# A two-layer graph network on one core: TensorE's tile loop 40 instructions later, the adjacency in half-chunk loads, the queries stored once

## The chip, the cores and the metric

The kernel runs on 1 core of a Trainium2 chip. The time is device microseconds of one execution. Three runs of the kernel before took 3124.57, 3149.95 and 3151.66 us; the median is 3149.95 us. The profiled execution took 3156.8 us, of which 3155.1 us are the span from its first to its last instruction.

## The reference

4096 nodes with 256 features, a dense 4096 x 4096 adjacency of zeros and ones, 8 heads of 64. Everything is float32.

```
q, k, v = x @ Wqs[h], x @ Wks[h], x @ Wvs[h]          # per head h, 4096 x 64
scores  = q @ k.T * 64 ** -0.5 + 0.01 * eye - 1e16 * (1 - max(adj, eye))
x = layernorm(x + sum_h softmax(scores) @ v @ Wo[h])
deg = sum(adj, axis=1) + 1e-5
x = layernorm(x + relu((adj / deg) @ x @ W_neigh.T + b_neigh + x @ W_self.T + b_self))
```

## The kernel before, in words

The program is written by hand for each engine, in five blocks (L259 ff.): SyncE issues every DMA, GpSimd makes the mask and low halves, TensorE (PE) multiplies, ScalarE and VectorE empty the banks. All order comes from semaphores; no scheduler moves anything. Each engine runs its own program, with its own loop over the tiles.

**Float32 by halves.** Most matmuls run on float16. A float32 value is split into a high and a low half, which are two stationary or two moving operands.

**The start (to about 210 us).** x is transposed, then four pairs of heads are projected to queries, four to keys, then the values. ScalarE writes the high half of a pair into `stage` (L832), VectorE the low half (L1022, L1025). `stage` has two buffers, so pair p waits for the DMAs of pair p-2 (`pair_out`, L829 f.). The 64 query DMAs (L299) take stage to `q_tiles` in DRAM; each head's 64 rows are written once. Because the scores need the queries on partitions 0 to 63 and again on 64 to 127 (against the high and the low half of the keys in `kstack`), SyncE then waits for all of them (L308), copies the whole of `q_tiles` onto its second half within DRAM (L311), waits for that (`q_doubled`, L313), loads the first tile's queries (L305), and only then issues the 16 key DMAs from stage to `kstack` (L321).

**The tiles (about 210 to 2800 us).** 32 tiles of 128 queries, 8 heads each, so 256 heads; the last pass and the first stand outside the loops. For a head, TensorE computes scores of 128 x 4096 in four chunks of 1024 (L619), VectorE adds the mask and takes the maximum (L1062), ScalarE takes the exponential (L855). The probabilities, 32 blocks of 128 x 128, must be transposed before they meet the values: 12 blocks by TensorE (L637), 16 blocks (chunks 2 and 3) by four DMA transposes into `crossT` (L341, L345, high and low), 4 blocks by one into `halfT` (L351). The high plane of chunk 2 is made by ScalarE (L862), that of chunk 3 by GpSimd (L505), the low planes by GpSimd (L511, L517). Then TensorE multiplies with the values: L648 for its own blocks, L665 for `crossT`, L657 for `halfT`. TensorE is on head g's values while the scores of head g+2 are made. Once a tile, L674 and L682 turn and project the attention of the tile before. In TensorE's tile loop (L720) a pass is straight code for 8 heads: 748 matmuls, 748 weight loads and 109 register, wait and branch instructions, 1605 in all. The second layer has a loop of its own (L811) with 274 instructions a pass.

**Planes that come free.** `high_plane[0]` exists once. ScalarE may overwrite it for the next head (L862) when both transposes of chunk 2 of the head before have landed (`crossed[0]`).

**The mask.** The adjacency rows of the next tile are loaded in four pieces of 128 x 1024 into three places in `landing` (L284), and GpSimd turns each to `addmask` (L491) in the slots of heads 5 and 6; in the slot of head 4 it makes the diagonal block (L471 to L483). SyncE's slot of head h issues the five transposes of head h+1, and pieces between or after them: piece 3 in slot 5 between the two pairs of transposes, piece 0 (of the tile after the next) in slot 7, piece 1 in slot 0, piece 2 in slot 1. It also loads each half of the next tile's queries in slots 3 and 7 (L305).

Of the kernel before, what the change touches and what calls it, by code (L numbers as in the profile page):

```python
# [5 lines left out]
P = 128  # L6
# [15 lines left out]
def gnn_two_layers(nc, x, adj, Wks, Wqs, Wvs, Wo, W_neigh, b_neigh, W_self, b_self, out):  # L22
# [38 lines left out]

    q_tiles = nc.dram_tensor("q_tiles", [T, 2, 2 * KD, 2, HH, P], F16, kind="Internal").ap()

    with ExitStack() as ctx:
# [3 lines left out]
        def sem(name):  # L68
            return ctx.enter_context(nc.semaphore(name))
# [133 lines left out]
        pair_out = [sem(f"pair_out_{i}") for i in range(2)]  # L203
        q_doubled, q_loaded = sem("q_doubled"), [sem(f"q_loaded_{i}") for i in range(2)]

# [58 lines left out]
        def _(sp):  # L264
# [17 lines left out]

            def load_piece(t, c):
                sp.dma_start(landing[:, c % 3, :], adj_rows[t][:, c * CHUNK:(c + 1) * CHUNK]).then_inc(piece_loaded[c], 16)  # L284

# [4 lines left out]
            for c in range(NC):  # L290
                if c == 3:
                    sp.wait_ge(mask_ready, 1)
                load_piece(0, c)
            for j in range(PAIRS):
                sp.wait_ge(kv_lo, (j + 1) * NS)
                tiles = slice(j * T // 4, (j + 1) * T // 4)
                for h in range(H):
                    for s in range(2):
                        sp.dma_start(q_tiles[tiles, h // HH, 0:KD, s, h % HH, :].rearrange("t k n -> k t n"),  # L299
                                     stage[(h % 2) * KD:(h % 2 + 1) * KD, j % 2, s,  # L300
                                           (h // 2) * CHUNK:(h // 2 + 1) * CHUNK].rearrange(
                                               "k (t n) -> k t n", n=P)).then_inc(pair_out[j % 2], 16)

            def load_q(t, part):
                sp.dma_start(q_sb[:, part].rearrange("p s h n -> p (s h n)"),  # L305
                             q_tiles[t, part].rearrange("k s h n -> k (s h n)")).then_inc(q_loaded[part], 16)

            for i in range(2):  # L308
                sp.wait_ge(pair_out[i], OUT_COUNT[2])
            for part in range(2):  # L310
                sp.dma_start(q_tiles[:, part, KD:2 * KD].rearrange("t k s h n -> t (k s h n)"),  # L311
                             q_tiles[:, part, 0:KD].rearrange("t k s h n -> t (k s h n)")).then_inc(q_doubled, 16)
            sp.wait_ge(q_doubled, 32)  # L313
            for part in range(2):
                load_q(0, part)

            for j in range(PAIRS):
                for s, ready in enumerate((kv_hi, kv_lo)):
                    sp.wait_ge(ready, (PAIRS + j + 1) * NS)
                    for e in range(2):  # L320
                        sp.dma_start(kstack[s * KD:(s + 1) * KD, 2 * j + e, :],  # L321
                                     stage[e * KD:(e + 1) * KD, j % 2, s, :]).then_inc(pair_out[j % 2], 16)

            sp.wait_ge(kv_filled, 2 * PAIRS * NS + T)
            for half in range(2):
                sp.dma_start(wo[half * KD:(half + 1) * KD], Wo.rearrange("(j e) k o -> e k j o", e=2)[half]
                             ).then_inc(wo_loaded, 16)

            def next_piece(t, c):

                if c == 3:
                    wait_apart(sp, mask_ready, t * NC + 1)
                else:
                    wait_apart(sp, mask_ready, (t - 1) * NC + (4 if c == 0 else MASK_COUNT[c]))
                load_piece(t, c)

# [30 lines left out]
            def slot(t, h):  # L367
                g1, h1, _ = head(t, h, 1)
                in_tiles = later(t, 0)
                more = in_tiles and (not isinstance(t, int) or t + 1 < T)  # L370
                if live(g1):
                    cross_high(g1, 1)
                    cross_low(g1, h1, 1)
                if h == 5 and more:
                    next_piece(t + 1, 3)
                if live(g1):
                    cross_high(g1, 0)
                    cross_low(g1, h1, 0)
                    cross_half(g1, h1)
                if h == 7 and in_tiles and (not isinstance(t, int) or t + 2 < T):  # L380
                    next_piece(t + 2, 0)
                if h == 0 and more:
                    next_piece(t + 1, 1)
                if h == 1 and more:
                    next_piece(t + 1, 2)
                if h == 2 and more:
                    wait_apart(sp, mask_ready, (t + 1) * NC)
                    load_diagonal(t + 1)
                if h == 3 and later(t, 1):
                    store_tile(t - 1)  # L390
                if h == 4 and later(t, 1):
                    next_x(t - 1)
                if h == 3 and more:
                    next_q(t, 0)
                if h == 7 and more:
                    next_q(t, 1)

            next_piece(1, 0)
            slot(-1, H - 1)
# [60 lines left out]
        def _(pool):  # L460
# [25 lines left out]
            def write_mask(t, c, diagonal):  # L486
                wait_apart(pool, piece_loaded[c], 16 * t + 16)
                if later(t, 1):
# [67 lines left out]
        def _(pe):  # L556
            pe.wait_ge(const_ready, 1)

# [53 lines left out]
            def scores(g, h, t, c):  # L612
                if c == 0 and h % HH == 0:
                    pe.wait_ge(q_loaded[h // HH], 16 * (t + 1))
                if later(g, 1) or c >= 2:
# [672 lines left out]
```

## Time and profile before

| | before |
|---|---|
| median of three runs | 3149.95 us |
| profiled execution | 3156.8 us |
| its span | 3155.1 us |
| PE busy | 2869.7 us (91%) |
| ACT busy | 2290.8 us (73%) |
| DVE busy | 2112.0 us (67%) |
| POOL busy | 1845.4 us (58%) |
| mean granted TensorE clock | 0.952 |

The busy time of an engine says how much work it has, not who sets the end. The page's slices show the same picture through the whole tile phase, so one tile pass can stand for the others; the waits before PE's instructions and the granted clock then say where its time goes. "issue" in the profile's answers is idle time for which no semaphore is the cause.

### The profile page before, as it was taken

The page shows a single profiled execution, that of the slowest core. Times are in us where ns is not written, and L with a number is a line of the kernel's source. Part 1 is how long each engine was busy: PE and PEld are TensorE (multiplying, and loading weights), DVE is VectorE, ACT ScalarE, POOL GpSimd, SP SyncE. Part 2 cuts the span into 40 slices and gives each one's busy share as a digit, 9 for nine tenths or more (in the row PEclk, how much of TensorE's full clock was granted, in tenths as well). Part 3 has the DMA queues.
Part 4 walks back from the last instruction along what each step waited for, and adds up shares of the span by engine and source line. Part 5 has one row for each costly group of instructions (what it writes and reads, how often), then busy time and mean ns, then how long its engine had stood idle before and what let it go on. Part 6 is the DMA issues. An engine that isn't in the chain of part 4 may idle for free.

```text
span 3155.1 us, 84187 instructions
## 1 busy us (share of the span) xinstructions
PE 2869.7 (91%) x26632; PEld 2043.8 (65%) x26632; DVE 2112.0 (67%) x4551; ACT 2290.8 (73%) x3970; POOL 1845.4 (58%) x1350
## 2 busy tenths in 40 slices
PE   8799888998899999988899998898889988989999
PEld 4347666666667766666666666666666666755555
DVE  3267676777777777776777777776767776755555
ACT  3258777777777777777788777777777777855664
POOL 0027676777777777767667777766767776720000
PEclk9899999999999999999999999999999999999999
DMA  7939999999999999999999999999999999973764
GB/s 191 236 66 181 159 164 163 169 165 169 167 168 165 166 170 172 171 170 165 164 171 170 168 169 165 166 168 163 166 165 168 169 169 166 161 206 148 268 244 171
DMA packets 1453863, 542.75 MB, mean 172 GB/s; under 512 B 1397872, under 2 KB 1423728, under 8 KB 1448304
## 3 DMA queue, kind: packets, MB, share of 16 engines
q1 hardware_dynamic: 1453552, 537.85, 89.5%
q8 instruction: 287, 4.70, 0.6%
q14 instruction: 24, 0.20, 0.0%
HBM read 176.95 MB, written 25.17 MB: 64 GB/s over the span
## 4 chain that ended last, share of the span: by engine, by line
PE 56%; SPq 16%; issue 11%; DMA 9%; POOL 5%; ACT 2%; DVE 0%; POOLq 0%; ACTq 0%; DVEq 0%
PE banks L619 17%; PE banks L665 8%; DMA crossT<-prob 7%; PE banks L788 7%; PE banks L637 7%; PE banks L648 6%; SPq L341 5%; SPq L345 5%; POOL prob L511 3%; PE banks L574 2%; SPq L351 2%; PE banks L657 2%; PE banks L777 2%; PE banks L682 2%; ACT prob L855 2%
## 5 line engine op out<-in xcount | busy, mean ns | idle before, releaser
L1062 DVE CUSTOM_DVE_ANT_0 prob<-banks,addmask 128x1024 f32<-128x1024 f32 x1024 | 1249.0, 1220 | 582.0 <-PE banks L619 407.1
L511 POOL TENSOR_TENSOR prob<-prob,flank 128x1024 f16<-128x1024 f32 x512 | 1087.9, 2138 | 164.6 <-ACT flank L862 136.1
L855 ACT ACTIVATE prob<-prob,neg_max 128x1024 f32<-128x1024 f32 x1024 | 1166.0, 1141 | 7.2 <-DVE neg_max L1069 7.2
L619 PE MATMUL banks<-kstack,q_sb 128*128 128x512 f16 x4096 | 1072.4, 397 | 63.3 <-issue 60.3
L619 PEld LDWEIGHTS banks<-kstack,q_sb 128*128 128x128 f16 x4096 | 392.1, 101 | 417.8 <-issue 126.4
L665 PE MATMUL banks<-vstack,crossT 128*128 128x128 f16 x8192 | 554.3, 222 | 85.0 <-DMA crossT<-prob 84.8
L874 ACT ACTIVATE probT<-banks 128x512 f16<-128x512 f32 x768 | 451.7, 588 | 226.6 <-PE banks L637 208.2
L505 POOL CAST flank<-prob 128x1024 f16<-128x1024 f32 x256 | 265.3, 1036 | 593.2 <-ACT prob L855 569.8
L1074 DVE TENSOR_TENSOR probT<-banks,probT 128x512 f16<-128x512 f32 x768 | 523.9, 682 | 112.3 <-ACT probT L874 103.5
L665 PEld LDWEIGHTS banks<-vstack,crossT 128*128 128x128 f16 x8192 | 488.0, 99 | 96.2 <-DMA crossT<-prob 95.6
L637 PE MATMUL banks<-ident,prob 128*128 128x128 f32 x3072 | 451.8, 283 | 95.1 <-issue 88.5
L648 PEld LDWEIGHTS banks<-vstack,probT 128*128 128x128 f16 x6144 | 419.4, 100 | 131.4 <-issue 8.8
L648 PE MATMUL banks<-vstack,probT 128*128 128x128 f16 x6144 | 480.3, 222 | 1.8 <-DVE probT L1074 1.8
L637 PEld LDWEIGHTS banks<-ident,prob 128*128 128x128 f32 x3072 | 362.1, 145 | 169.5 <-issue 106.3
L862 ACT ACTIVATE flank<-prob 128x1024 f16<-128x1024 f32 x256 | 270.4, 1056 | 187.8 <-DMA crossT<-prob 186.5
L517 POOL TENSOR_TENSOR prob<-prob 128x512 f16<-128x512 f32 x256 | 296.7, 1159 | 137.1 <-ACT prob L869 136.6
L788 PE MATMUL banks<-vstack 128*128 128x512 f16 x1024 | 241.2, 379 | 0.0
L855 ACT ACTIVATION_READ_ACCUMULATOR prob<-prob,neg_max 128x1 f32 x1024 | 197.0, 192 | 0.0
L880 ACT ACTIVATE row_low<-banks,inv_sum 128x64 f32<-128x64 f32 x256 | 78.6, 307 | 120.6 <-PE banks L657 118.9
L869 ACT ACTIVATE prob<-prob 128x512 f16<-128x512 f32 x256 | 158.3, 618 | 0.0
L657 PE MATMUL banks<-vstack,halfT 128*128 128x128 f16 x2048 | 158.1, 221 | 0.0
L788 PEld LDWEIGHTS banks<-vstack 128*128 128x128 f16 x1024 | 95.0, 98 | 91.6
(88 smaller groups left out, 1862.2 us busy)
## 6 DMA issues: line engine op xcount, KB each, us to landing
flank<-in_adj_dram SPq DMA_DIRECT2D x128, 512.0 KB, 4.5
addmask<-in_adj_dram SPq DMA_DIRECT2D x16, 2048.0 KB, 7.7
flank<-in_adj_dram SPq DMA_DIRECT2D x16, 2048.0 KB, 9.3
q_sb<-q_tiles SPq DMA_DIRECT2D x64, 256.0 KB, 3.1
q_tiles<-vstack SPq DMA_DIRECT2D x64, 128.0 KB, 2.5
kstack<-vstack SPq DMA_DIRECT2D x16, 512.0 KB, 8.9
crossT<-flank SPq DMA_TRANSPOSE x512, 3.5
crossT<-prob SPq DMA_TRANSPOSE x512, 3.4
```

The source lines that it names most:

```text
L511: pool.tensor_tensor(low_plane(h, i), prob[:, h % 2, first:first + CHUNK], high_plane[:, i, :], ALU.subtract).then_inc(plane_low_ready[i], 1)
L517: pool.tensor_tensor(planes[:, 1, :], prob[:, h % 2, HALF * SUB:(HALF + 1) * SUB], planes[:, 0, :], ALU.subtract).then_inc(half_low_ready, 1)
L619: mm = pe.matmul(score_ps[c % 2][:, b, :], q_sb[:, h // HH, part, h % HH, :], kstack[:, h, c * CHUNK + b * SUB:c * CHUNK + (b + 1) * SUB], ...
L637: mm = pe.transpose(bank_of(k)[:, b * P:(b + 1) * P], prob[:, h % 2, m * P:(m + 1) * P], ident[:, :])
L648: mm = pe.matmul(av_ps, probT[:, k, b, part, :], vstack[:, h, TURNED[k] * BS + b, :], start=(k == 0 and b == 0 and part == 0), stop=False)
L665: mm = pe.matmul(av_ps, crossT[:, i, part, b, :], vstack[:, h, CROSS[i] * CB + b, :], start=False, stop=False)
L788: mm = pe.matmul(banks[:, 4 + i, :], adjT[i][:, m * P:(m + 1) * P], gsplit[:, m].rearrange("p s d -> p (s d)"), start=(m == 0), stop=(m == ...
L855: act.activation(cols, cols, ACT.Exp, bias=neg_max[:, h % 2:h % 2 + 1], accum_out=chunk_sum[:, h % 2, c:c + 1]).then_inc(exp_ready, 1)
L862: act.activation(high_plane[:, 0, :], prob[:, h % 2, 2 * CHUNK:3 * CHUNK], ACT.Copy).then_inc(plane_high_ready[0], 1)
L874: act.activation(probT[:, k, :, 0, :], bank_of(k).rearrange("p (b q) -> p b q", b=BS), ACT.Copy).then_inc(hi_ready, 1)
L1062: dve.tensor_tensor_reduce(prob[:, h % 2, cols], score_ps[c % 2].rearrange("p b n -> p (b n)"), addmask[:, cols], 1.0, LOWEST, ALU.add, AL ...
L1074: dve.tensor_tensor(probT[:, k, :, 1, :], bank_of(k).rearrange("p (b q) -> p b q", b=BS), probT[:, k, :, 0, :], ALU.subtract).then_inc(lo_ ...
```

## The change

Three things are changed.

1. Ahead of TensorE's program stand 81 waits on `const_ready` where there was one. The built program has 40 instructions more there, since two waits share an instruction. Nothing else on TensorE is changed, so its tile loop begins 40 instructions later in its program, and all that follows too.
2. A piece of the adjacency is loaded as two halves of 128 x 512: eight loads for each tile, at most two in a head's slot. The slots are given in the diff; (3, 1) now stands after the transposes of slot 5, and pieces 0 to 2 are spread over slots 7, 0, 1, 2 and 4. GpSimd waits for both halves.
3. `q_tiles` holds the queries once. The copy within DRAM and its wait are gone; each load of queries is two DMAs of 64 partitions from the same DRAM rows. The first tile's queries are loaded after the keys' DMAs.

```diff
-    q_tiles = nc.dram_tensor("q_tiles", [T, 2, 2 * KD, 2, HH, P], F16, kind="Internal").ap()
+    q_tiles = nc.dram_tensor("q_tiles", [T, 2, KD, 2, HH, P], F16, kind="Internal").ap()
...
-            def load_piece(t, c):
-                sp.dma_start(landing[:, c % 3, :], adj_rows[t][:, c * CHUNK:(c + 1) * CHUNK]).then_inc(piece_loaded[c], 16)
+            def load_piece(t, c, half):
+                cols = slice(half * SUB, (half + 1) * SUB)
+                sp.dma_start(landing[:, c % 3, cols], adj_rows[t][:, c * CHUNK + half * SUB:c * CHUNK + (half + 1) * SUB]
+                             ).then_inc(piece_loaded[c], 16)
...
             def load_q(t, part):
-                sp.dma_start(q_sb[:, part].rearrange("p s h n -> p (s h n)"),
-                             q_tiles[t, part].rearrange("k s h n -> k (s h n)")).then_inc(q_loaded[part], 16)
-
-            for i in range(2):
-                sp.wait_ge(pair_out[i], OUT_COUNT[2])
-            for part in range(2):
-                sp.dma_start(q_tiles[:, part, KD:2 * KD].rearrange("t k s h n -> t (k s h n)"),
-                             q_tiles[:, part, 0:KD].rearrange("t k s h n -> t (k s h n)")).then_inc(q_doubled, 16)
-            sp.wait_ge(q_doubled, 32)
-            for part in range(2):
-                load_q(0, part)
+
+                for e in range(2):
+                    sp.dma_start(q_sb[e * KD:(e + 1) * KD, part].rearrange("p s h n -> p (s h n)"),
+                                 q_tiles[t, part].rearrange("k s h n -> k (s h n)")).then_inc(q_loaded[part], 16)
...
+            for part in range(2):
+                for i in range(2):
+                    sp.wait_ge(pair_out[i], OUT_COUNT[2])
+                load_q(0, part)
+
...
                 if h == 5 and more:
-                    next_piece(t + 1, 3)
+                    next_piece(t + 1, 3, 0)
                 if live(g1):
                     cross_high(g1, 0)
                     cross_low(g1, h1, 0)
                     cross_half(g1, h1)
+                if h == 5 and more:
+                    next_piece(t + 1, 3, 1)
                 if h == 7 and in_tiles and (not isinstance(t, int) or t + 2 < T):
-                    next_piece(t + 2, 0)
+                    next_piece(t + 2, 0, 0)
                 if h == 0 and more:
-                    next_piece(t + 1, 1)
+                    if later(t, 1):
+                        next_piece(t + 1, 0, 1)
+                    next_piece(t + 1, 1, 0)
                 if h == 1 and more:
-                    next_piece(t + 1, 2)
+                    next_piece(t + 1, 1, 1)
+                if h == 2 and more:
+                    next_piece(t + 1, 2, 0)
+                if h == 4 and more:
+                    next_piece(t + 1, 2, 1)
...
-                wait_apart(pool, piece_loaded[c], 16 * t + 16)
+                wait_apart(pool, piece_loaded[c], 32 * t + 32)
...
-            pe.wait_ge(const_ready, 1)
+
+
+            for _ in range(81):
+                pe.wait_ge(const_ready, 1)
```

SyncE's program at the end of the query stores, before the change (rows of q_tiles<-vstack are L299, then the copy, the first loads of queries, the first key DMAs):

```order
L299 DMA q_tiles<-vstack 64x8x128 x15
L311 DMA q_tiles<-q_tiles 32x2x32768 [waits pair_out_1,pair_out_0]
L311 DMA q_tiles<-q_tiles 32x2x32768
L305 DMA q_sb<-q_tiles 128x1024 [waits q_doubled]
L305 DMA q_sb<-q_tiles 128x1024
L321 DMA kstack<-vstack 64x4096 [waits kv_hi]
L321 DMA kstack<-vstack 64x4096
```

and with it:

```order
L302 DMA q_tiles<-vstack 64x8x128 x15
L317 DMA kstack<-vstack 64x4096 [waits kv_hi]
L317 DMA kstack<-vstack 64x4096
...
L310 DMA q_sb<-q_tiles 64x1024 [waits pair_out_1,pair_out_0]
L310 DMA q_sb<-q_tiles 64x1024
```

The key DMAs follow the query stores at once; the first queries are loaded behind all 16 of them.

SyncE's program in the slot of head 5 (the transposes are head 6's), before the change:

```order
L341 DMA_TRANSPOSE crossT<-flank 128x8x128 [waits plane_high_ready_1,av_done]
L345 DMA_TRANSPOSE crossT<-prob 128x8x128 [waits plane_low_ready_1]
L284 DMA flank<-in_adj_dram 128x1024 [waits mask_ready]
L341 DMA_TRANSPOSE crossT<-flank 128x8x128 [waits plane_high_ready_0,av_done]
L345 DMA_TRANSPOSE crossT<-prob 128x8x128 [waits plane_low_ready_0]
L351 DMA_TRANSPOSE halfT<-prob 128x8x128 [waits half_low_ready,av_done]
```

and with it:

```order
L342 DMA_TRANSPOSE crossT<-flank 128x8x128 [waits plane_high_ready_1,av_done]
L346 DMA_TRANSPOSE crossT<-prob 128x8x128 [waits plane_low_ready_1]
L285 DMA flank<-in_adj_dram 128x512 [waits mask_ready]
L342 DMA_TRANSPOSE crossT<-flank 128x8x128 [waits plane_high_ready_0,av_done]
L346 DMA_TRANSPOSE crossT<-prob 128x8x128 [waits plane_low_ready_0]
L352 DMA_TRANSPOSE halfT<-prob 128x8x128 [waits half_low_ready,av_done]
L285 DMA flank<-in_adj_dram 128x512 [waits mask_ready]
```

Half of piece 3 has moved behind the slot's transposes.

The head of TensorE's tile loop, the same rows before and after (L720 is the loop in the kernel before; a MATMUL row stands for as many weight loads too):

```order
L720 ISA
L634 ISA
L637 MATMUL banks<-ident,prob 128x128 x4
L626 REGISTER_ALU
L634 REGISTER_ALU
L637 MATMUL banks<-ident,prob 128x128 x4
L616 ISA
L619 MATMUL banks<-kstack,q_sb 128x512 x8
```

Ahead of the first matmul of L619 stand 21 instructions: 5 of the sequencer, 8 matmuls and 8 weight loads. Their order is not changed; only their place in the program is.

## Rows read from the trace of the kernel before

**Rows 1.** The page: span, and PE's groups with their counts.
```profile
span 3155.1 us, 84187 instructions
...
L619 PE MATMUL banks<-kstack,q_sb 128*128 128x512 f16 x4096 | 1072.4, 397 | 63.3 <-issue 60.3
```

**Rows 2.** Waits of PE, 366 to 2725 us: waited for, us in total, times, longest.
```profile
PE banks L637 <- issue: 88.5, 29, 3.7
PE banks L665 <- DMA crossT<-prob: 74.5, 52, 3.6
PE banks L619 <- issue: 60.3, 29, 2.7
```

**Rows 3.** Timeline of PE across one loop end: start, us, line, count, idle before.
```profile
1588.27 0.61 PE L657 MATMUL banks<-vstack,halfT 128*128 128x128 f16 x8
1591.64 1.09 PE L637 MATMUL banks<-ident,prob 128*128 128x128 f32 x8 [2.77 <-issue]
1595.16 3.59 PE L619 MATMUL banks<-kstack,q_sb 128*128 128x512 f16 x8 [2.43 <-issue]
...
1605.36 0.61 PE L657 MATMUL banks<-vstack,halfT 128*128 128x128 f16 x8
...
1606.68 1.89 PE L619 MATMUL banks<-kstack,q_sb 128*128 128x512 f16 x8
```

**Rows 4.** The tile loop's own instructions: duration ns min/median/max, first and last start.
```profile
L720 PEldq COMPARE_BRANCH  x30: 83/4068/4822, 365.4 to 2724.1; - x30
L720 PEldq MOVE  x1: 29/29/29, 286.3 to 286.3; - x1
```

**Rows 5.** The second layer's loop, the same view.
```profile
L811 PEldq COMPARE_BRANCH  x14: 83/215/241, 2905.0 to 3131.0; - x14
```

**Rows 6.** DMA queues of three stretches: 0:366, 1588:1669, 2930:3130 (packets, MB, share).
```profile
q8 instruction: 16, 0.26, 0.3%
...
q8 instruction: 9, 0.15, 0.8%
...
q1 hardware_dynamic: 6595, 49.26, 66.6%
```

**Rows 7.** Windows: us, busy (instructions) of each engine, clock, DMA share, GB/s.
```profile
0.00:366.00 366.00, 326.01 (x1954) 191.41 (x1955) 188.93 (x354) 196.01 (x347) 127.38 (x103) 0.96 0.81 167
1588.00:1669.00 81.00, 73.35 (x760) 55.53 (x758) 58.30 (x125) 63.85 (x116) 58.14 (x43) 0.96 0.98 170
1588.00:1600.00 12.00, 6.80 (x42) 4.18 (x40) 4.48 (x11) 4.86 (x11) 5.02 (x4) 0.75 1.02 168
236.00:246.00 10.00, 8.28 (x90) 6.02 (x89) 6.74 (x16) 7.00 (x14) 6.47 (x4) 1.00 1.14 192
306.00:316.00 10.00, 10.00 (x105) 7.49 (x104) 7.71 (x18) 8.92 (x16) 7.16 (x5) 1.00 1.14 211
```

**Rows 8.** Timeline of PE after the loop's last pass: the first head outside it.
```profile
2724.82 0.61 PE L657 MATMUL banks<-vstack,halfT 128*128 128x128 f16 x8
...
2733.61 0.61 PE L657 MATMUL banks<-vstack,halfT 128*128 128x128 f16 x8
```

**Rows 9.** Waits, 286 to 366 us: the loop's first pass.
```profile
PE banks L665 <- DMA crossT<-prob: 5.9, 3, 4.1
```

**Rows 10.** Timeline of SyncE in slot 5 of a tile.
```profile
1650.19 0.34 SPq L284 DMA_DIRECT2D flank<-in_adj_dram  x1
1650.75 1.24 SPq L341 DMA_TRANSPOSE crossT<-flank  x1
1652.09 2.19 SPq L345 DMA_TRANSPOSE crossT<-prob  x1
1654.49 1.23 SPq L351 DMA_TRANSPOSE halfT<-prob  x1
```

**Rows 11.** Timelines of ScalarE and PE there, and of GpSimd's last mask piece.
```profile
1657.92 1.06 ACT L862 ACTIVATE flank<-prob 128x1024 f16<-128x1024 f32 x1 [2.52 <-DMA crossT<-prob]
...
1657.94 1.07 PE L665 MATMUL banks<-vstack,crossT 128*128 128x128 f16 x16 [1.46 <-DMA crossT<-prob]
...
1658.42 1.04 POOL L491 TENSOR_SCALAR addmask<-flank 128x1024 f32<-128x1024 f32 x1
```

**Rows 12.** DMA issues: count, KB each, median us from issue to landing.
```profile
flank<-in_adj_dram SPq DMA_DIRECT2D x128, 512.0 KB, 4.5
...
crossT<-prob SPq DMA_TRANSPOSE x512, 3.4
...
diag_mask<-in_adj_dram SPq DMA_DIRECT2D x32, 64.0 KB, 1.9
```

**Rows 13.** Timelines of SyncE, ScalarE and PE at the query copy.
```profile
87.49 1.30 SPq L311 DMA_DIRECT2D q_tiles<-q_tiles  x2
...
129.02 2.56 ACT L832 ACTIVATE vstack<-banks 128x512 f16<-128x512 f32 x5 [28.60 <-DMA kstack<-vstack]
...
130.39 2.08 PE L574 MATMUL banks<-prob,wreg 128*128 128x512 f32 x2 [16.88 <-DVE vstack L1025]
...
135.67 0.34 PEld L574 LDWEIGHTS banks<-prob,wreg 128*128 128x128 f32 x1 [0.52 <-issue]
136.50 0.19 PEld L574 LDWEIGHTS banks<-prob,wreg 128*128 128x128 f32 x1 [0.49 <-issue]
136.93 0.19 PEld L574 LDWEIGHTS banks<-prob,wreg 128*128 128x128 f32 x1 [0.24 <-issue]
```

**Rows 14.** Timeline of PE, its first matmuls.
```profile
6.91 3.52 PE L568 MATMUL banks<-ident,vstack 128*128 128x128 f32 x16 [6.91 <-DMA vstack<-in_x_dram]
```

More of the change, by code:

```diff
@@ L203, in gnn_two_layers @@
         pair_out = [sem(f"pair_out_{i}") for i in range(2)]
-        q_doubled, q_loaded = sem("q_doubled"), [sem(f"q_loaded_{i}") for i in range(2)]
+        q_loaded = [sem(f"q_loaded_{i}") for i in range(2)]
         scores_ready, masked_ready, neg_max_ready = (
@@ L292, in _ @@
                     sp.wait_ge(mask_ready, 1)
-                load_piece(0, c)
+                for half in range(2):
+                    load_piece(0, c, half)
             for j in range(PAIRS):
@@ L298, in _ @@
                     for s in range(2):
-                        sp.dma_start(q_tiles[tiles, h // HH, 0:KD, s, h % HH, :].rearrange("t k n -> k t n"),
+                        sp.dma_start(q_tiles[tiles, h // HH, :, s, h % HH, :].rearrange("t k n -> k t n"),
                                      stage[(h % 2) * KD:(h % 2 + 1) * KD, j % 2, s,
@@ L327, in _, with next_piece @@
                              ).then_inc(wo_loaded, 16)
-            def next_piece(t, c):
+            def next_piece(t, c, half):
                 if c == 3:
@@ L334, in next_piece @@
                     wait_apart(sp, mask_ready, (t - 1) * NC + (4 if c == 0 else MASK_COUNT[c]))
-                load_piece(t, c)
+                load_piece(t, c, half)
             def cross_high(g, i):
@@ L396, in slot @@
                     next_q(t, 1)
-            next_piece(1, 0)
+            for half in range(2):
+                next_piece(1, 0, half)
             slot(-1, H - 1)
@@ L613, in scores @@
                 if c == 0 and h % HH == 0:
-                    pe.wait_ge(q_loaded[h // HH], 16 * (t + 1))
+                    pe.wait_ge(q_loaded[h // HH], 32 * (t + 1))
                 if later(g, 1) or c >= 2:
```

## The prediction

> **What bounds the kernel now.** I read the page first: PE is busy for 91% of the span, and no other engine comes near [rows 1]. So I asked what PE waits for in the tile loop, 366 to 2725 us. Three rows hold all of it [rows 2]: 88.5 us of "issue" before L637 and 60.3 us of "issue" before L619, 29 times each, and 74.5 us for a DMA transpose (crossT) before L665. The loop's branch was taken 29 times between 365.4 and 2724.1 us [rows 4]: a pass takes (2724.1 - 365.4) / 29 = 81.3 us, and the two issue stalls come once a pass, 148.8 / 29 = 5.1 us.
>
> The timeline across one loop end shows the place [rows 3]. After head 7's last matmuls PE stands for 2.77 us, does the 8 matmuls of L637, stands for 2.43 us, and then runs L619 x8 in 3.59 us where the next head needs 1.89 us: TensorE's clock has fallen from its upper level (2.4 GHz) to the lower (1.2 GHz); over 1588 to 1600 us the granted share is 0.75 [rows 7]. From L657 to L657 this head takes 17.1 us. The first head behind the loop's exit, which has no jump before it, takes 2733.61 - 2724.82 = 8.8 us for the same work [rows 8]. The jump costs 8.3 us a pass; 5.1 us are idle time, some 3 us the low clock.
>
> The branch itself lasts 4.07 us (median), the second layer's 0.2 us [rows 4, 5]. The instruction queue says why [rows 6]: q8 fetches 9 packets in this pass, about one every 9 us, and none in the 200 us of the second layer's loop. To 366 us it fetched 16 packets of 0.26 / 16 MB = 16 KB, while PE ran 1954 + 1955 instructions [rows 7] and some 150 of its sequencer: about 256 instructions a packet. I call this a block.
>
> **The 40 instructions.** The second stall stands ahead of the loop's 22nd instruction, so a block ends there: the loop begins 21 instructions before the end of a block. A pass of 1605 then covers 21 + 6 x 256 + 48: parts of 8 blocks. With the next one, fetched ahead, that is 9, the number of packets seen. Begun 40 later, it starts 19 instructions into a block and covers 19 + 1605 = 6 x 256 + 88: 7 blocks, 8 with the one ahead.
>
> The second stall then goes in any case: behind the jump come 237 instructions of the same block, about 10 us of work, and a fetch takes about 3.5 (2.43 of idle and the 1.09 before it). The first goes only if the blocks are still there. The trace bounds how many are kept. In the second layer a pass of 274 instructions touches at least 2 blocks and one ahead and nothing is fetched again, so 3 stay [rows 5, 6]. Of 9, not one stays. So the store holds 3 to 8; a store that drops its oldest block misses all 9 even if it is short by one. I forecast that 8 fit, so that no block is fetched in the loop after its first pass; it is the likelier of the cases, not a sure one.
>
> The Trainium skill (Advanced Engine Details and Errata, "Sequencer Memory" and "ISA Cache") gives TensorE 128 KB in lines of 16 KB, which would be 8, but says there that there are only 2 lines; Runtime: NRT & Kernel Launch, "Instruction fetch mechanics", says that a taken branch out of a two-page window waits for a fetch. By two lines the first stall stays and the sum is that of rival A below. The trace disagrees with two: the second layer's loop runs through at least two blocks and a third that was fetched ahead, without a fetch.
>
> What is the pass without the jump's cost? 81.3 - 5.1 - 3.0 = 73.2 us. But the stall is also where the others catch up. The loop's first pass, which falls in from above without a jump, took 365.4 - 286.3 = 79.1 us [rows 4], with 5.9 us of waits for crossT [rows 9] where a usual pass has 74.5 / 29 = 2.6. So without a stall between 0 and 5.8 us come back. I take 3.6, somewhat above the middle: 13.8 MB pass through the DMA engines in a pass (170 GB/s x 81 us), which in 75 us needs 184 GB/s, and busy stretches of 10 us reach 192 and 211 [rows 7], so it fits with little room.
>
> The waits themselves stand ahead of work that starts only at 6.91 us, when x lands [rows 14]; the 40 more would have to take over 170 ns each to be felt, and I price them at nothing.
>
> **The pieces.** The wait for crossT is longest in head 6. SyncE issues piece 3 (512 KB) at 1650.19 and the low transpose of chunk 2 behind it at 1652.09, which takes 2.19 us to issue [rows 10]; it lands at about 1657.9, 5.8 us after its issue, where 3.4 is the median [rows 12]. ScalarE and PE both wait for that landing, 2.52 and 1.46 us [rows 11]. This is a ring: ScalarE's plane, GpSimd's low half, the transposes, the next head's plane. A load takes 1.9 us at 64 KB and 4.5 at 512 KB [rows 12], so half a piece should take about 3.0 and stand 1.3 us less in the way. I take 1.3 us, and 0.7 us for a low-clock stretch that follows the longer waits: -2.0 us a pass (bounds 0 and -3).
>
> Added are 4 more piece loads and 2 more query loads a pass, 0.34 us of SyncE each [rows 10], 2 us in eight slots of 8.3 us; they stand in front of the next head's transposes, whose lateness PE shows only in heads 5 and 6 of this pass. Without that cover they are the slow rival. The second half of piece 3 is now issued after L351, at about 1656 in these rows, and lands at 1659 to 1660; GpSimd takes it at 1658.42 [rows 11]. A wait of 0.6 to 2 us may appear there; it delays head 7's planes, and head 7 had no wait on PE. I price it at 0, bound 2 us.
>
> A pass comes to 73.2 + 3.6 - 2.0 = 74.8 us: 6.5 us less, over 29 passes **-189 us**. The tiles outside the loop's jumps are left alone.
>
> **The start.** The copy in DRAM is issued at 87.49 and SyncE goes on at 115.7; the key DMAs behind it come so late that ScalarE waits 28.60 us for a stage buffer, until 129.02 [rows 13]. PE has eight banks to run ahead in and stands for 16.88 us; then its weight loads come every 0.86 us instead of 0.43 until 136.5, 3 us lost to the low clock. Without the copy the first key DMAs go out at 88 and four of them need 129.0 - 116.6 = 12.4 us: they land at 100, when ScalarE asks for the buffer. So **-20 us** (17 to 22; not 28.6, since PE is the bound there). The queries' first loads now come behind the key DMAs, and are needed at the first scores, when the values' projection is over too. Next late there is the same wait at the values as before, for the last pair's keys.
>
> **Sum.** 3156.8 us (the profiled execution, 1.7 over its span) - 189 - 20 = 2948. The median of the runs is 6.9 below that execution: 2941. I say **2940 us**.
>
> **Rivals.**
> A: the store keeps fewer than 8 blocks; the first stall stays. Gone are 2.1 us a pass and perhaps 1.5 of low clock, and with the pieces' 2.0 a pass saves 5.6, 162 us in all with nothing given back, since there is still a stall to catch up in: 3156.8 - 162 - 20 - 7 = 2968. With no gain on clock and pieces it is 3070. For it: three blocks are all that the trace proves. Chance 0.20.
> B: all fetches go, but the DMA ring becomes the bound, as in the first pass. The pass is 78 us: 29 x 3.3 + 20 = 116 less: 3034. For it: the DMA share is 0.98 over a pass and above 1 in many stretches [rows 7]. Against: the loads are spread now. Chance 0.12.
> C: the block's edge isn't where I put it and both stalls stay. Then only the start and 1 to 2 us of pieces a pass come: about 3090. Against: 9 packets and the place of the second stall agree. Chance 0.06.
> D, slower: a load costs by its number, not by its bytes. Eight loads of about 3 us are 24 us of ring time a pass against four of 4.5, 18 us. If head 7's slack doesn't hold the late half of piece 3, GpSimd waits 2.4 us at every tile, PE follows, and each wait draws some 2.2 us of low clock after it. It decides once (3, 1) lands over 3 us after GpSimd asks for it. With both stalls in place: 29 x 4.6 = 133 more, 20 less at the start: 3263. Chance 0.04.
> The forecast has 0.58.
>
> **Range and chances.** The forecast's own range is 2875 to 3010 (a pass of 72.5 to 77.2 us). To 2865 on the low side and 3040 on the high side it takes in most of A and B and leaves out C, D and the tails, under 0.2. About 1% of 3150, 31 us, is what a measurement here tells from no change. All cases but D are faster by more: faster 0.94, within 1% 0.03, slower 0.03.
>
> **What would show it.** The q8 row: about 30 packets instead of 287 if 8 blocks fit; near 8 a pass if not. The rows "PE L637 <- issue" and "PE L619 <- issue" gone, or the second alone. L720's branch at 0.2 us or at 4. L657 to L657 over the loop end 8.8 us (forecast) or 12 to 14 (A). In head 6 a wait for crossT under 1.5 us; GpSimd's mask piece (L491) waiting for a DMA if the late half hurts. ScalarE's row of 28.6 us gone. The forecast is wrong if the branch stays long, or if waits for crossT grow beyond 5 us a pass.

## The result, and the profile after

The changed kernel takes 2833.7 us (median of 4 runs, 2832.5 to 2836.0), the kernel before beside it 3149.2 (3124.6 to 3151.7). The ratio is 0.900, with a 95% interval of 0.895 to 0.905: 10% faster. The prediction said 2940 with a range of 2865 to 3040. It had the direction and the cost of the jump, but the kernel is 106 us faster than that and lies below the range. The profiled execution took 2833.4 us, 323 less than that of before.

The page of the changed kernel (span; PE's busy time; the instruction queue), then the tile loop's own instructions (duration ns min/median/max, first and last start):

```profile
span 2831.5 us, 84892 instructions
...
PE 2756.0 (97%) x26632; PEld 1987.1 (70%) x26632; DVE 2094.5 (74%) x4551; ACT 2286.7 (81%) x3970; POOL 1843.5 (65%) x1350
...
q8 instruction: 27, 0.44, 0.1%
```

```profile
L733 PEldq COMPARE_BRANCH  x30: 76/208/251, 341.8 to 2400.2; - x30
L733 PEldq MOVE  x1: 29/29/29, 265.9 to 265.9; - x1
```

PE is busy for 97% of the span where it was 91%. The branch lasts 0.21 us where it lasted 4.07 [rows 4]. q8 fetched 27 packets in the whole kernel; before it fetched 9 in each pass [rows 6]. A pass is (2400.2 - 341.8) / 29 = 71.0 us, against 81.3.

PE's waits in the loop, 340 to 2420 us, and a window of one pass (us, busy and instructions of PE, PEld, DVE, ACT, POOL, granted clock, DMA share, GB/s):

```profile
PE banks L632 <- DVE chunk_max L1075: 25.3, 31, 1.6
PE banks L678 <- DMA crossT<-prob: 8.8, 27, 0.7
```

```profile
1500.00:1571.00 71.00, 69.93 (x751) 53.72 (x749) 57.69 (x125) 63.52 (x114) 57.82 (x43) 1.00 0.94 190
```

Both "issue" rows of [rows 2] are gone, 148.8 us, and the wait for crossT fell from 74.5 to 8.8. The clock is granted in full where it was 0.96 over a pass [rows 7]. A new wait has come, 25.3 us before L632 (the scores; L619 in the kernel before). PE over one loop end, at 1546.3:

```profile
1546.90 0.61 PE L670 MATMUL banks<-vstack,halfT 128*128 128x128 f16 x8
1547.35 1.04 PE L650 MATMUL banks<-ident,prob 128*128 128x128 f32 x8
1548.23 1.89 PE L632 MATMUL banks<-kstack,q_sb 128*128 128x512 f16 x8
...
1555.69 0.61 PE L670 MATMUL banks<-vstack,halfT 128*128 128x128 f16 x8
```

These are the instructions of [rows 3]. No idle time stands ahead of L650 (L637 before), and L632 x8 takes 1.89 us instead of 3.59. From L670 to L670 it is 8.79 us.

I measured the same distance for all eight heads of the 29 passes that follow a jump. The kernels are those of this study, sorted into passes whose branch was short ("hit") and those whose branch took over 1 us ("miss"). The first head includes the jump.

```
kernel              passes    h0     h1    h2    h3    h4    h5     h6    h7    pass
before              29 miss  16.86  10.13  8.34  8.34  8.35  8.96  11.86  8.50  81.33
changed             29 hit    8.80  10.13  8.34  8.34  8.34  8.34   8.91  9.81  71.01
e1_shift            29 hit    8.79  10.13  8.34  8.34  8.35  8.34   9.44  8.65  70.37
e2_pieces           15 hit    8.79  10.13  8.34  8.34  8.34  8.34   8.64  9.80  70.72
e2_pieces           14 miss  17.57  10.13  8.34  8.34  8.55  9.25  10.25  9.44  81.87
e4_noshift          13 hit    8.79  10.13  8.34  8.34  8.34  8.34   9.03  9.74  71.06
e4_noshift          16 miss  17.66  10.13  8.34  8.34  8.56  9.95  10.44  9.47  82.89
e_s20               29 miss  18.46  10.13  8.34  8.34  8.36  9.74  10.40  9.89  83.66
e_s215              19 hit    8.79  10.13  8.34  8.34  8.34  8.34   8.93  9.86  71.07
e_s215              10 miss  15.99  10.13  8.34  8.34  8.94  9.92   9.78  9.73  81.17
v2_front            29 hit    8.79  10.13  8.34  8.34  8.34  8.34   9.62  8.64  70.54
v3_front_noshift    29 miss  16.85  10.13  8.34  8.34  8.53  9.92  11.32  8.61  82.03
```

The first two rows are the result: 8.06 us a pass are gone at the jump, 0.62 in head 5, 2.95 in head 6, and 1.31 have come in head 7. That is 10.3 us, 299 us over 29 passes. The rest of the 323 lies ahead of the jumps: the first head of the attention ends 18.8 us earlier (at 205.8 instead of 224.6), tile 0 saves 1.7 and the loop's first pass 4.0 (75.0 instead of 79.0).

### The profile page after: what moved, and what is told of

It reads as the page before. It is cut to its first block, busy times and chain, and to the rows that moved or that the text cites. A ratio compares the mean times of both kernels' runs of the same rounds, so it can differ in the third digit from the quotient of the medians.

```text
span 2831.5 us, 84892 instructions
## 1 busy us (share of the span) xinstructions
PE 2756.0 (97%) x26632; PEld 1987.1 (70%) x26632; DVE 2094.5 (74%) x4551; ACT 2286.7 (81%) x3970; POOL 1843.5 (65%) x1350
## 4 chain that ended last, share of the span: by engine, by line
PE 58%; SPq 20%; issue 8%; POOL 6%; DMA 5%; DVE 2%; ACT 1%; POOLq 0%; DVEq 0%; ACTq 0%
PE banks L632 16%; PE banks L678 8%; PE banks L801 8%; SPq L346 7%; SPq L342 6%; PE banks L661 6%; PE banks L650 6%; PE banks L587 4%; SPq L352 3%; POOL prob L521 2%; PE banks L670 2%; PE banks L790 2%; PE banks L695 2%; DMA crossT<-prob 2%; POOL addmask L501 2%
## 5 line engine op out<-in xcount | busy, mean ns | idle before, releaser
L632 PE MATMUL banks<-kstack,q_sb 128*128 128x512 f16 x4096 | 1015.4, 379 | 30.7 <-DVE chunk_max L1075 27.2
L632 PEld LDWEIGHTS banks<-kstack,q_sb 128*128 128x128 f16 x4096 | 377.1, 98 | 359.1 <-DVE chunk_max L1075 54.3
L678 PE MATMUL banks<-vstack,crossT 128*128 128x128 f16 x8192 | 541.3, 219 | 15.5 <-DMA crossT<-prob 15.4
L661 PEld LDWEIGHTS banks<-vstack,probT 128*128 128x128 f16 x6144 | 407.2, 98 | 125.0 <-DVE wreg L1102 2.0
L678 PEld LDWEIGHTS banks<-vstack,crossT 128*128 128x128 f16 x8192 | 477.5, 98 | 21.5 <-DMA crossT<-prob 21.5
L661 PE MATMUL banks<-vstack,probT 128*128 128x128 f16 x6144 | 468.4, 219 | 1.6 <-DVE probT L1087 1.6
L650 PE MATMUL banks<-ident,prob 128*128 128x128 f32 x3072 | 426.6, 274 | 4.4 <-ACT prob L868 2.5
L650 PEld LDWEIGHTS banks<-ident,prob 128*128 128x128 f32 x3072 | 346.4, 140 | 61.4 <-ACT prob L868 11.1
L501 POOL TENSOR_SCALAR addmask<-flank 128x1024 f32<-128x1024 f32 x128 | 133.8, 1046 | 50.0 <-DMA flank<-in_adj_dram 34.9
L670 PE MATMUL banks<-vstack,halfT 128*128 128x128 f16 x2048 | 156.1, 219 | 0.1
```

The costliest lines, as they stand in the source:

```text
L632: mm = pe.matmul(score_ps[c % 2][:, b, :], q_sb[:, h // HH, part, h % HH, :], kstack[:, h, c * CHUNK + b * SUB:c * CHUNK + (b + 1) * SUB], ...
L650: mm = pe.transpose(bank_of(k)[:, b * P:(b + 1) * P], prob[:, h % 2, m * P:(m + 1) * P], ident[:, :])
L661: mm = pe.matmul(av_ps, probT[:, k, b, part, :], vstack[:, h, TURNED[k] * BS + b, :], start=(k == 0 and b == 0 and part == 0), stop=False)
L678: mm = pe.matmul(av_ps, crossT[:, i, part, b, :], vstack[:, h, CROSS[i] * CB + b, :], start=False, stop=False)
```

## The experiments

Each kernel was run beside the kernel before on the same chip. Four sets were run; in them the kernel before took 3156.5, 3152.9, 3152.6 and 3149.1 us.

**First set: the parts alone.** Theory N says that nothing is given back without the stall and the parts add up. Theory W says that whole pieces need the stall to catch up in, so that the shift alone gives less.

The shift alone, whole pieces, queries doubled:

```diff
-            pe.wait_ge(const_ready, 1)
+            for _ in range(81):
+                pe.wait_ge(const_ready, 1)
```

> The kernel before with only TensorE's program begun 40 instructions later; whole pieces, the copy of the queries stays. Theory N (nothing is given back: the stall's slack was not used): a pass loses its 8.1 us of jump cost and nothing else, 81.3 to 73.2 us, 29 x 8.1 = 235 us, 2915 us in all. Theory W (whole pieces need the slack: without the stall each pass looks like the first pass of the kernel before, 79.1 us): a pass of 76 to 79 us, 2998 to 3085 us, with more than 4 us a pass of waits for crossT. Both: q8 about 27 packets, branch 0.2 us.

It took 2837.0 us (2836.3 to 2844.6), ratio 0.899 (0.897 to 0.902), where the whole change has 0.900. Its q8 row and its branch:

```profile
q8 instruction: 27, 0.44, 0.1%
```

```profile
L721 PEldq COMPARE_BRANCH  x30: 76/208/251, 364.8 to 2405.6; - x30
```

A pass is 70.4 us, shorter than in the changed kernel. W falls. N is right in kind, but its 2915 us are 78 too many, for the loss that ends is larger than I had it: with the same whole pieces head 6 went from 11.86 to 9.44.

Half pieces alone (the diff of the pieces, one wait, queries doubled):

> The kernel before with only the half-chunk pieces in their new slots; the loop's jump still costs its fetches. Theory N: the pieces are worth what they show in heads 5 to 7 of the changed kernel against before (8.96 + 11.86 + 8.50 to 8.34 + 8.91 + 9.81), 2.3 us a pass, 67 us: 3083 us. Theory W: with the stall's slack there the pieces matter less, 0 to 1.5 us a pass: 3105 to 3150 us.

3027.5 us, ratio 0.959 (0.951 to 0.967). The four runs took 3003, 3006, 3049 and 3073 us; the profiled one is that of 3003, with 152 packets of q8. Neither theory had a time this short, and I hadn't foreseen the reason: 15 of 29 passes fetched nothing at all, although the loop begins where it did before. Those passes take 70.7 us, the others 81.9, no shorter than before. So the half pieces gain nothing by themselves; with them about half of the passes hit. A miss costs some 11 us here, so six more of them would give the longest run; that is an estimate, since only one execution was profiled.

Queries stored once, alone:

> The kernel before with only the queries stored once (no copy in DRAM, two loads of 64 partitions each). Both theories: the start is 17 to 22 us shorter, 3130 us; ScalarE's wait of 28.6 us for a key DMA gone, TensorE's idle 16.9 us before L574 gone. If the doubled query loads hurt in the tiles, it is above 3135 us.

3153.6 us, ratio 0.999 (0.997 to 1.001). That is the case of the expectation in which the doubled loads hurt. The first head ends 20 us earlier (204.6), yet a pass takes 81.7 us instead of 81.3, mostly in head 5 (9.53 instead of 8.96), and the profiled span is only 13 us shorter; the medians don't differ beyond the noise.

The changed kernel without the shift:

> The changed kernel with one wait on const_ready again, so that the tile loop stands where it stood. Theory N: before less start (19) less pieces (67): 3064 us, so the shift is worth 230 us with half pieces and 235 us with whole ones, the parts simply add. Theory W: 3085 to 3130 us, and the shift is worth 250 us or more with half pieces but well under 200 with whole ones. Both: q8 287 packets, branch 4 us.

3024.8 us (2994 to 3082), ratio 0.953 (0.947 to 0.959), 170 packets, 16 of 29 passes missed. Both theories had 287 packets and 3064 us or more. The DMA queues of 1435 to 1705 us, in which it jumps three times with a short branch:

```profile
q1 hardware_dynamic: 168488, 51.53, 95.2%
```

There is no q8 row under it. Not even the ninth block, the one ahead of the pass's last, is fetched in these passes.

**Second set: where the loop begins.** In the changed kernel the loop stands 40 instructions later than before. Here it stands 20, 22, 200 and 215 later (41, 45, 401 and 431 waits). By the prediction's blocks of 256 the passes lie in 8, 7, 7 and 8 blocks, and one is fetched ahead.

```diff
-            for _ in range(81):
+            for _ in range(41):
```

> The changed kernel with its loop only 20 instructions later than before instead of 40: it begins one instruction before a block's end, so a pass lies in 8 blocks, 9 with the one fetched ahead. Theory COUNT (a pass is safe when its blocks and the one ahead are at most 8, whatever the place of the edge): as with the unshifted loop, 2990 to 3080 us, 100 to 290 packets of q8, a branch of about 4 us in many passes. Theory EDGE (what hurts is a jump to a place 20 or so instructions ahead of an edge, as the second stall lay there): one instruction ahead of the edge is as bad or worse, 3000 to 3150. Both slow; with the next kernel it fixes the edge to two instructions.

> The changed kernel with its loop 22 instructions later than before: it begins one instruction behind the edge, a pass lies in 7 blocks, 8 with the one ahead. COUNT: as fast as the changed kernel, 2834 us within 6, about 27 packets, branch 0.2 us. If my place of the edge is off by a few instructions, it is as the kernel with 20. EDGE: fast too, the next edge is 255 instructions away.

Two instructions make 366 us: 20 later took 3204.2 us (ratio 1.017, 1.011 to 1.023), longer than either theory had it, 22 later 2837.9 (0.900, 0.895 to 0.906). q8 and the branch with 20, then with 22:

```profile
q8 instruction: 287, 4.70, 0.6%
```

```profile
L733 PEldq COMPARE_BRANCH  x30: 82/4080/4927, 340.9 to 2767.0; - x30
```

```profile
q8 instruction: 26, 0.43, 0.1%
```

```profile
L733 PEldq COMPARE_BRANCH  x30: 76/208/242, 343.2 to 2405.3; - x30
```

So the edge lies within those two instructions, where the second stall of [rows 3] had put it. With one instruction of the block left behind the jump, one long stall stands where there were two (PE's timeline with 20):

```profile
1520.43 1.97 PE L650 MATMUL banks<-ident,prob 128*128 128x128 f32 x8 [7.39 <-issue]
```

> The changed kernel with its loop 200 instructions later than before: it begins 77 instructions ahead of an edge and ends 8 ahead of one, 7 blocks, 8 with the one ahead. The 320 more waits ahead of the first matmul may cost the start up to 15 us (they run in tens of ns each, and x lands at 6.9 us). COUNT: 2834 to 2850 us, about 28 packets, branch 0.2. EDGE (a short piece of block behind the jump): 77 instructions are some 3 us of work, about a fetch, so little or no stall: 2834 to 2870.

2852.2 us (ratio 0.905, 0.900 to 0.910), 27 packets, a pass of 71.1 us. The first head ends at 221.3 instead of 206.1 with 22: the added waits cost the start 15 us, all of its loss, and PE's first matmul begins at 23.4 us instead of 6.7. The 80 of the changed kernel can't be told from none: the first matmul begins at 6.73 us, when x has landed, where it was 6.91 in the kernel before.

> The changed kernel with its loop 215 instructions later than before: it begins 62 instructions ahead of an edge and ends 7 behind one, so a pass lies in 8 blocks, 9 with the one ahead. COUNT: misses return in many or all passes, 2950 to 3080 us, over 100 packets. EDGE: as the kernel with 200, within 10 us of it, since 15 instructions change nothing at the jump's target.

2892.6 and 2951.7 us in two runs, too few for an interval. The profiled one had 117 packets and 10 passes missed of 29. The jump's target is no nearer to an edge there than 62 instructions, so EDGE falls: what counts is how many blocks a pass touches. The profiled one is the longer. A missed pass has only the first of the two stalls and takes 16.0 us in head 0, 1.7 less than in e4_noshift with both.

**Third set: pieces and queries under the shift.**

> The kernel before with the shift of 40 and the queries stored once; the mask's pieces stay whole, six a tile. ADD (the parts add up once the jump is free): the shift alone took 2837 us and the queries take 19 to 20 off the start: 2817 to 2820, faster than the changed kernel by 15; its pass is 70.4 us. EATEN (the two more query loads stand in front of transposes and take 0.3 us a pass, as they did without the shift): 2826 to 2832, near the changed kernel, with over 40 us of waits for crossT in the loop.

2831.7 us (2830 to 2835), ratio 0.897. EATEN holds in time: the pass is 70.7 instead of 70.4 us, and tile 0 is longer too, so 5 of the start's 19 us are left. The waits for crossT are 29 us, not over 40.

> The kernel before with the shift of 40 and the half pieces; the queries as before. ADD: the changed kernel's 2834 and the 19 us of the start again: 2852 to 2855. EATEN: 8 to 10 less than that, 2843 to 2846, since the query loads are gone from the loop. Head 7 waits 1.3 us as in the changed kernel.

2840.6 us (2839 to 2842), ratio 0.900. Again EATEN: 70.6 us a pass instead of 71.0. With the shift, half pieces instead of whole ones cost 0.3 us a pass.

What makes head 7 wait is the late half of piece 3. In the changed kernel, SyncE, GpSimd, VectorE and PE at 1534 to 1541 us:

```profile
1534.50 0.40 SPq L285 DMA_DIRECT2D flank<-in_adj_dram  x1
```

```profile
1537.69 1.04 POOL L501 TENSOR_SCALAR addmask<-flank 128x1024 f32<-128x1024 f32 x1 [1.19 <-DMA flank<-in_adj_dram]
```

```profile
1539.23 1.23 DVE L1075 CUSTOM_DVE_ANT_0 prob<-banks,addmask 128x1024 f32<-128x1024 f32 x1 [1.43 <-POOL addmask L501]
```

```profile
1540.52 1.04 PE L632 MATMUL banks<-kstack,q_sb 128*128 128x512 f16 x4 [0.66 <-DVE chunk_max L1075]
```

The load is issued behind five transposes, GpSimd waits for it, and the wait goes on to PE. Two kernels issue it earlier. The first puts it between chunk 2's high and low transposes; the second:

```diff
+                if h == 5 and more:
+                    next_piece(t + 1, 3, 0)
                 if live(g1):
                     cross_high(g1, 1)
                     cross_low(g1, h1, 1)
                 if h == 5 and more:
-                    next_piece(t + 1, 3, 0)
+                    next_piece(t + 1, 3, 1)
...
-                if h == 5 and more:
-                    next_piece(t + 1, 3, 1)
```

> The changed kernel, with the late half of piece 3 issued between the high and the low transpose of chunk 2 in slot 5 instead of behind both, some 3 us earlier. LATE HALF (it alone makes head 7 wait): head 7 falls from 9.81 to 8.4 to 8.6 us, and 29 x 1.3 = 38 us go: 2796, if the transpose behind it isn't later. RING (what leaves head 7 comes back in head 6, since the low transpose now lands later): head 6 from 8.9 to 9.4 or more, 2815 to 2834.

> The changed kernel, with the first half of piece 3 issued at the start of slot 5 and the late half where the first one stood, both ahead of chunk 2's transposes. LATE HALF: head 7 at 8.4 us; with head 6 unchanged 2796, and the same bytes ahead of the transposes as in the whole piece, so head 6 may go to 9.4 as with the shift alone: 2811. RING: 2815 or more; if SyncE has to wait at the slot's start for the buffer of piece 3, all transposes of the slot are late and it is slower than the changed kernel.

v1 took 2826.8 us (2824.8 to 2827.7), with 9.80 us in head 6 and 8.65 in head 7; v2 took 2818.2 (2815.3 to 2822.3), ratio 0.893 (0.889 to 0.896). PE's waits of v2, 366 to 2380 us:

```profile
PE banks L678 <- DMA crossT<-prob: 30.0, 29, 1.4
```

Head 7 waits no more (9.81 to 8.64), but head 6 goes from 8.91 to 9.62. RING holds for most of it in both. That the mask's bytes stand either in front of the transposes or late for GpSimd fits both kernels; v2's pass wins 0.5 us, not 1.3. v2 is the fastest kernel here.

**Fourth run: why only half of the passes missed.** The hit passes appeared in kernels with nine blocks whose head 7 waits for the late half. v2 has no such wait; this is v2 with one wait on `const_ready`, so with nine blocks.

> The fastest kernel so far (the changed one with both halves of piece 3 ahead of chunk 2's transposes), with its loop put back to where it begins 21 instructions ahead of a block's end: 9 blocks a pass with the one ahead. It asks why the two kernels with half pieces and 9 blocks missed in only 12 and 16 of 29 passes, and those with whole pieces in all. HEAD 7 (where PE waits 1.3 us in the last head, its sequencer reaches the jump with less lead, and often before the ninth block is asked for; here head 7 doesn't wait): all 29 passes stall, 287 packets, 2818 + 29 x 8.1 = 3053 us and up to 3085 with longer waits in heads 5 and 6. RHYTHM (it is the half pieces or something else in them, wherever they are issued): 10 to 20 passes stall, 100 to 200 packets, 2900 to 3010 us.

3151.0 us (3145 to 3156), ratio 1.001 (0.999 to 1.003). All 29 passes missed; its q8 row, its branch, and PE's waits from 366 to 2380 us:

```profile
q8 instruction: 287, 4.70, 0.6%
```

```profile
L733 PEldq COMPARE_BRANCH  x30: 83/4059/4812, 341.0 to 2719.9; - x30
```

```profile
PE banks L678 <- DMA crossT<-prob: 82.8, 54, 2.8
PE banks L650 <- issue: 71.7, 24, 3.7
PE banks L632 <- issue: 52.2, 24, 2.4
```

HEAD 7 is right in the count and RHYTHM falls: the same half pieces, issued where PE doesn't wait for them in the last head, save no pass. HEAD 7's time, 3085 us at most, was 66 too short, since it priced a miss at 8.1 us: a pass takes 82.0 us here and 70.5 in v2. (The two kernels that it names had 14 and 16 passes missed, not 12 and 16.) Between this kernel and v2 stand 80 waits on a semaphore that has long been set, and they are worth 333 us.

## Why the prediction was right or wrong

- **The jump: right.** The stalls and the low clock were priced at 8.1 us a pass; head 0 lost 8.06. The place of the block's edge, the blocks of 256 instructions and the forecast that 8 fit are borne out by 20 against 22 instructions. The two named stalls went. q8 has 27 packets, forecast about 30, the branch 0.21 us, the head over the loop's end 8.79 us, forecast 8.8.
- **"So without a stall between 0 and 5.8 us come back. I take 3.6": wrong, and this is the step that failed.** Nothing came back. e1_shift has the same pieces and no stall, and its pass is 10.96 us shorter (81.33 against 70.37) where 8.1 - 3.6 = 4.5 was forecast: heads 5 and 6 became 3.0 us shorter (8.96 + 11.86 against 8.34 + 9.44). About 1.7 of the 3.0 is PE's wait for crossT. It is 74.5 us over the 29 passes before [rows 2], and with the shift alone (366 to 2400 us; total, times, longest):

```profile
PE banks L666 <- DMA crossT<-prob: 25.6, 29, 1.7
```

Part of the rest is the clock: over head 6 the granted share was 0.93 before and is 1.00 with the shift (means of 29 passes). The stall wasn't where the others catch up; it brought waits five heads later. Within one kernel it shows too: the missed passes of e4_noshift have 9.95 and 10.44 us in heads 5 and 6, its hit passes 8.34 and 9.03. In every kernel with misses a miss costs 10 to 13 us, 7 to 10 in head 0 and the rest later. The loop's first pass, on which I rested the term, was no fair sample of a pass without a jump: it follows tile 0, and it is still 4 us longer than the others in the changed kernel (75.0 against 71.0), though all passes there are without a stall.
- **The pieces' 2.0 us in heads 5 and 6: wrong.** Between kernels that both have the shift, half pieces shorten head 6 by 0.7 to 0.8 us and lengthen head 7 by 1.1 to 1.2. I had the late half at 0 with a bound of 2. By the rows that I gave, half a piece stands 4.5 - 3.0 = 1.5 us less in the way, not 1.3; that is not what failed. I named the wait that would show it, GpSimd's L501 (L491 before) for a DMA, and it is there.
- **The sum of the pass.** 81.3 - 8.1 + 3.6 - 2.0 = 74.8 was forecast, 71.0 measured. 29 x 3.8 = 110 us come from this. The 3.8 is what two larger errors of opposite sign leave: the shift gave 6.5 us a pass more than I had for it, and the pieces with the query loads, which were to give 2.0, cost 0.6 (70.37 against 71.01). So the sum came nearer than its terms, and that is luck. Tile 0 and the first pass, which I had left alone, add 5.7, the start takes 1.2 back: the profiled execution is 115 below the 2948 of the sum. The median is 106 below the forecast, since I had taken 7 off for the median against the execution, and the changed kernel's two agree.
- **The start: right.** 18.8 us against 20 (17 to 22). ScalarE's wait of 28.6 us and PE's of 16.88 [rows 13] are gone, and the next one, 12.1 us of ScalarE for the last keys, stands in both kernels, as I had said. That the added query loads are free was wrong by 0.3 to 0.4 us a pass, some 10 us.
- **The rivals.** A, with the first stall left, falls: a store of 8 blocks holds the pass. B, the DMA ring as the bound, falls: 190 GB/s at a share of 0.94, and crossT is waited for 0.3 us a pass. C falls with the edge. D had the right wait at over twice its size (25 us for L632 in the loop, 0.9 a pass, where D had 2.4), and the low clock that it added to it didn't come: the granted share is 1.00.
- **"A store that drops its oldest block misses all 9 even if it is short by one": right only when the ninth is fetched.** Without the shift it is fetched in every pass of the kernel before and of v3_front_noshift, and not in about half of those in which PE waits in head 7. In the passes missed in v3_front_noshift a q8 packet starts 0.7 to 1.7 us before the branch. In e4_noshift the first packet of a missed pass starts 0.3 to 1.4 us behind the branch's start in 12 of 16.

By each part: the shift alone has the ratio 0.899 of the whole change's 0.900. Under the shift, queries once are worth 5 to 7 us (2837.0 to 2831.7, 2840.6 to 2833.7) and half pieces cost 2 to 4 (2831.7 to 2833.7, 2837.0 to 2840.6). These are differences between sets in which the kernel before varies by 7 us, so they are no more than small; the passes go the same way.

Two things stay open. Why a stall lengthens heads 4 to 6 was not settled. A row of SyncE's waits (366 to 2400 us) bears on it: its transposes wait for PE to free crossT for 186.7 us in the kernel before (25 passes) and for 26.3 with the shift alone (29).

```profile
SPq L260 <- PE banks L665: 186.7, 105, 6.0
```

```profile
SPq L260 <- PE banks L666: 26.3, 55, 0.8
```

So the stalled PE holds the transposes back and a lead is lost. That this lead is what heads 5 and 6 lack is argued, not shown. The other is what exactly decides, in a pass with a wait in head 7, whether the ninth block is fetched. With PE's wait it can be left out; e_s20, with 68 instructions of the last block ahead of the branch, missed all passes although head 7 waits there too, and with 7 instructions (e_s215) only 10 of 29 missed. The ninth block's packet starts 2.0 to 2.9 us ahead of the branch in 22 of the 29 passes of e_s20, and 0.6 to 1.5 us behind it in all 10 missed passes of e_s215; yet in 5 passes of e_s20 it starts behind it too, and they missed as well. Most of this fits a race between the request and the jump, but no run shows the request.

## What to carry to other kernels

If a loop's branch lasts microseconds and q8 fetches in every pass, count the blocks of 256 instructions that the pass touches, with the one behind it; TensorE's loop here was free of fetches with 8 and not with 9. One block fewer, by moving the loop some tens of instructions, was worth 10% here, and it is cheaper to try than any change of work. When you remove a stall, take the later waits of the same pass as part of its cost rather than as time that comes back, and look for a sample without it among steady passes, never in the first one. A kernel that stands at such an edge can also make other edits look good: the half pieces alone measured 4% faster because half of the passes escaped the fetches, not because the loads were shorter.

## What the runs showed of the hardware

- TensorE keeps at least 8 blocks of 16 KB: in e4_noshift, whose pass lies in 8, three jumps in a row went without a packet. A pass over 7 with one ahead fetched nothing after its first in the eight kernels that had it, a pass over 8 with one ahead missed 29 times of 29 in four kernels and 10 to 16 times in three. The Trainium skill (Advanced Engine Details and Errata, "Sequencer Memory" and "ISA Cache") has 128 KB in lines of 16 KB, which agrees with the 8; that there are only 2 lines does not.
- A missed jump costs more than its fetch: 4 us of branch, 7.2 to 9.7 us in its head, and 10 to 13 us over its pass.
- The block behind the last one is not always fetched: passes with nine blocks ran through without one packet.
- 80 more waits on a semaphore that is set, ahead of the first matmul, don't show (it begins at 6.73 us, 6.91 before); with 400 it begins at 23.4 us and the start is 15 us longer.
